# Statistics from the unnormalised first batch, modulation used by halves and quarters of the features, and four weight units in one pass over x

## The chip, the cores and the metric

The kernel runs on the 8 cores of one Trainium2 chip. The cores share no data: each computes 256 positions of both batches and reads what it needs from device memory. The metric is the device time of the slowest core in microseconds (us); before the change it is 503.21, the median of three runs (502.4 to 503.48). Differences under about 0.2% can't be told from no change.

## The reference

`x` is (2, 2048, 1024), `c` (2, 1024), `wmod` (1024, 6144), `W_gate` and `W_up` (2752, 1024), `W_down` (1024, 2752), all float32.

```python
mod = (silu(c) @ wmod).reshape(2, 6, 1, 1024)        # sa, ca, ga, sb, cb, gb
ga, gb = sign(g) * maximum(abs(g), 0.25)             # for each of the two gates
h = layernorm(x) * (1 + ca) + sa
q = transpose(h, (2, 0, 1))                          # feature, batch, position
prob = softmax(einsum('lnc,lmc->lnm', q, q) / sqrt(2048))
x = x + ga * (h + transpose(einsum('lnm,lmc->lnc', prob, q), (1, 2, 0)))
h = layernorm(x) * (1 + cb) + sb
x = x + gb * ((silu(h @ W_gate.T) * (h @ W_up.T)) @ W_down.T)
```

The attention is between the two batches, one 2x2 table of scores for each feature, and each score is a sum over all 2048 positions. So a feature's scores follow from five sums over positions of the normalised input (sum of each batch, sum of squares of each, sum of the products of the two) and from `sa` and `ca`.

## The kernel before

Every engine has its own instruction stream, written out by hand in the order in which it runs, with semaphore waits between them. Nothing is reordered by a planner. There are four stages.

**Statistics.** `x` comes as 16 pairs (`NPAIR`) of 128 positions of both batches, 1 MB each, into a ring of 8 buffers `xt` (`XRING`). For each pair VectorE (DVE) computes mean and variance (`statistics`, L473 and L476), ScalarE (ACT) the root (L346), DVE the reciprocal and the shift (`scales`, L486 and L489) and the normalised first batch (L494), ACT the normalised second batch (L353) and squares (L361), and GpSimd (POOL) the product of the batches (`cross`, L307) and the square of the first batch for five of the pairs (L302). TensorE (PE) adds up over positions (`sums`, L741 for sums and squares, L749 for products after each second pair). The two pairs that hold the core's own positions are pairs 4 and 5; PE turns them to features first, as they are (`x_f`) and normalised (`xhat_f`), with `turn_own` (L724), and ACT copies them out of PSUM with `keep_own` (L339).

**Modulation.** `wmod` comes in 12 parts of 512 columns, 2 MB each, through four buffers `wm`. PE multiplies a part (`modulate`, L762), the rows are copied (`keep_rows`, L390), turned to features (`turn_rows`, L773) and taken by DVE (`take`, L524). Parts 0 to 3 are `sa` and `ca`, 4 and 5 the gate `ga`, 6 to 9 `sb` and `cb`, 10 and 11 `gb`. The first four are multiplied between the pairs, after sums 5, 9, 13 and 15 (`AFTER_SUM`).

**Middle.** PE turns the sums to features (L814), DVE computes scores and coefficients for all 1024 features at once (L537 to L587, many small operations that wait for one another), with the gate in the coefficients. ACT computes `scaled` (L401), DVE and POOL add up `x_f` (L596, L602, L314), PE sums it over features (L787) and spreads the mean (L781), DVE centres (`xd`, L609), ACT squares (L408), then root, reciprocal (L622), spread, and `xn_part` (L624). The second modulation gives `x_raw` (L426 and L638), which is split into `x_hi` (L430) and `x_lo` (L619, L325).

**FFN.** The weights are 43 units of 128 rows (`NUNIT`), 0.5 MB each, in a ring of 5; each is split into `w_hi` by ACT (L414) and `w_lo` by DVE (L614, unit 1 by POOL, L318), and a product is three matmuls (hi with hi, hi with lo, lo with hi), so the first matrix needs 43 x 8 x 3 = 1032 matmuls of 512 columns. Units 0 and 1 (a tile is two units, gate and up) are multiplied while `x_hi` and `x_lo` come out feature block by feature block, in one pass over x (L864, L875, L876); the other tiles follow (L891 to L893). Then comes the down projection, 520 matmuls (L917 to L920), `x_f` is completed (L701) and stored. Parts 10 and 11 are multiplied by DVE during the FFN (`gb_products`); part 11 is loaded after unit 17.

Of the kernel before, what the change touches and what calls it, by code (L numbers as in the profile page):

```python
# [29 lines left out]
FIRST_OWN = 4  # L30
TURN_AHEAD = 2
XRING = 8
CROSS_RING = 4
POOL_SQUARES = (2, 5, 8, 11, 14)
# [3 lines left out]
NCOL = HALF // P  # L38
QP = 32
# [3 lines left out]
PART_COUNTS = (4, 2, 4, 2)  # L43
FIRST_PART = [sum(PART_COUNTS[:i]) for i in range(len(PART_COUNTS))]
NPART = sum(PART_COUNTS)
FIRST_G = FIRST_PART[3]
GB_SLOT = 2
AFTER_PAIR = (7, 12)
AFTER_SUM = (5, 9, 13, 15)
MAX_ROWS = max(PART_COUNTS) * NB  # L50
GB_AFTER_UNIT = 17
GB_TILES = (2, 9)
GB_ROWS, GB_KEPT, GB_TURNED, GB_TAKEN = 13, 14, 15, 16
# [3 lines left out]
W_RING = 5  # L57
NJ = NTILE // 2
# [3 lines left out]
POOL_TILES = (0, 1, 2, 4, 5, 6)  # L62
DVE_LO = (0, 2, 4, 6)
# [3 lines left out]
assert PART_COUNTS[3] * NB == NQUARTER  # L67
# [3 lines left out]
def build(nc, x, wmod, wgu, wgn, wdn, cT, eye, sel, out):  # L71
# [33 lines left out]

# [28 lines left out]
    rstd = [small(f"rstd{r}", [NB]) for r in range(2)]  # L134
    shift = [small(f"shift{r}", [1]) for r in range(2)]
# [5 lines left out]
    gate = small("gate", [2, NB, KD])  # L141
    gate_sign = small("gate_sign", [2, NB, KD])
# [3 lines left out]
    coef_pad = small("coef_pad", [3 * NB * KD + QP - 1])  # L146
    coef = coef_pad[:, 0:3 * NB * KD].rearrange("p (c n k) -> p c n k", c=3, n=NB)
# [4 lines left out]
    SUMS, ROWS, MEAN, VAR, RSTD = (0, 1), (3, 0, 5, 5), 7, 1, 6  # L152
# [55 lines left out]
    with block as block:  # L208
# [74 lines left out]
        def _(pool):  # L283
# [681 lines left out]
```

## Time and profile before

| | us |
|---|---|
| median of the runs | 503.21 |
| span of the profiled execution, core 7 | 495.2 |
| spans of the eight cores | 491.3 to 495.2 |
| last product of the batches added up on PE | 89.6 |
| centring of x on DVE begins | 115.8 |
| first matmul of the FFN | 130.3 |
| first matmul after the pass over x | 145.3 |
| last matmul | 491.7 |

The span runs from the first instruction to the last; 8.0 us of the median lie around it. The chain of waits is read in order of time, from left to right what released what. Times of PE in it are steps from one matmul to the next; in the timeline a duration goes to the end of the instruction, so operations that follow one another overlap there by some 0.08 us.

### The profile page before, as it was taken

Reading aid. Unit: us, or ns where it says so; the run is one execution under the profiler, and the core shown is the slowest. Engines: PE = TensorE matmul, PEld = TensorE weight load, DVE = VectorE, ACT = ScalarE, POOL = GpSimd, SP = SyncE. Lnnn points to the kernel's source line nnn. Section 1 sums busy time; section 2 is a strip of 40 time slices with the busy share of each in tenths; the row PEclk is TensorE's granted clock in tenths of the full one; section 3 lists DMA queues with packets and bytes.
Section 4 is the critical chain, followed back from the end, with each engine's and each line's share of the span. In section 5 each row is a group of like instructions: output and inputs, shape, how many; then the busy total and the mean of one; then the engine's idle time right before and its main releaser. Section 6 shows DMA issues by size and latency. Waiting matters only on the chain.

```text
span 495.2 us, 5897 instructions; the slowest of 8 cores (491.3 to 495.2 us)
## 1 busy us (share of the span) xinstructions
PE 448.2 (91%) x2424; PEld 330.0 (67%) x2424; DVE 248.0 (50%) x395; ACT 179.7 (36%) x228; POOL 66.7 (13%) x45
## 2 busy tenths in 40 slices
PE   0389588978689999999999999999999999999997
PEld 0134122443468888888888878888888777788775
DVE  2899999497973456614356643343425332322100
ACT  2598777364572322214333222232424121221100
POOL 1357677142320000000000000000000000000000
PEclk9999987997899999999999999999999999999999
DMA  7999999999522222273322224323006334234000
GB/s 219 342 334 338 338 334 345 332 336 337 196 82 90 85 87 85 85 255 120 135 85 86 85 85 145 143 92 130 35 1 234 102 115 135 73 129 138 21 23 21
DMA packets 14140, 78.59 MB, mean 159 GB/s; under 512 B 1824, under 2 KB 1952, under 8 KB 10528
## 3 DMA queue, kind: packets, MB, share of 16 engines
q1 hardware_dynamic: 14112, 78.21, 46.7%
q8 instruction: 19, 0.31, 0.2%
q14 instruction: 9, 0.07, 0.0%
HBM read 76.10 MB, written 2.10 MB: 158 GB/s over the span
## 4 chain that ended last, share of the span: by engine, by line
PE 75%; DVE 8%; ACT 1%; issue 1%; DVEq 0%; ACTq 0%
PE ps L891 15%; PE ps L893 15%; PE ps L892 15%; PE ps L920 8%; PE ps L917 8%; PE ps L919 8%; DVE x_f L596 2%; PE ps L741 1%; PE ps L762 1%; DVE x_raw L638 1%; DVE xd L624 1%; PE ps L773 1%; DVE xd L609 1%; DVE w_lo L614 1%; DVE bn L473 1%
## 5 line engine op out<-in xcount | busy, mean ns | idle before, releaser
L891 PE MATMUL ps<-x_hi,w_hi 128*128 128x512 f32 x328 | 127.9, 390 | 0.8 <-DVE w_lo L614 0.8
L893 PE MATMUL ps<-x_hi,w_lo 128*128 128x512 f32 x328 | 127.6, 389 | 0.0
L892 PE MATMUL ps<-x_lo,w_hi 128*128 128x512 f32 x328 | 127.6, 389 | 0.0
L614 DVE TENSOR_TENSOR w_lo<-w_raw,w_hi 128x1024 fp32r<-128x1024 f32 x42 | 51.4, 1230 | 68.6 <-ACT w_hi L414 68.0
L891 PEld LDWEIGHTS ps<-x_hi,w_hi 128*128 128x128 f32 x328 | 61.6, 188 | 14.7 <-DVE w_lo L614 1.2
L892 PEld LDWEIGHTS ps<-x_lo,w_hi 128*128 128x128 f32 x328 | 61.6, 188 | 12.8
L893 PEld LDWEIGHTS ps<-x_hi,w_lo 128*128 128x128 f32 x328 | 61.6, 188 | 12.7
L920 PE MATMUL ps<-h_hi,d_lo 128*128 128x512 f32 (+1 forms) x176 | 69.3, 394 | 0.0
L917 PE MATMUL ps<-h_hi,d_hi 128*128 128x512 f32 x176 | 69.2, 393 | 0.0
L414 ACT CAST w_hi<-w_raw 128x1024 fp32r<-128x1024 f32 x43 | 45.1, 1054 | 64.0 <-DMA w_raw<-wgu 63.6
L741 PE MATMUL ps<-xt,unit 128*32 128x512 f32 x128 | 37.7, 723 | 32.4 <-ACT sq L361 32.0
L919 PE MATMUL ps<-h_lo,d_hi 128*128 128x512 f32 x168 | 65.4, 389 | 0.0
L649 DVE TENSOR_TENSOR d_lo<-d_raw,d_hi 128x1408 fp32r<-128x1408 f32 x16 | 26.0, 1626 | 61.8 <-ACT d_hi L436 61.7
L441 ACT ACTIVATE h_raw<-ps 128x512 f32<-128x512 f32 (+1 forms) x22 | 13.2, 600 | 92.9 <-PE ps L893 92.9
L436 ACT CAST d_hi<-d_raw 128x1408 fp32r<-128x1408 f32 x16 | 22.0, 1377 | 67.7 <-DMA d_raw<-wdn 67.7
L473 DVE BATCH_NORM_STATS2 bn<-xt 128x6 f32<-128x512 f32 x64 | 39.6, 682 | 11.8 <-DMA xt<-x 10.5
L741 PEld LDWEIGHTS ps<-xt,unit 128*32 128x32 f32 x128 | 8.1, 123 | 54.2 <-issue 54.2
L676 DVE TENSOR_TENSOR h_raw<-ps,h_raw 128x512 f32<-128x512 f32 (+1 forms) x22 | 15.2, 692 | 57.4 <-ACT h_raw L441 57.4
L307 POOL TENSOR_TENSOR cross<-xt 128x1024 f32<-128x1024 f32 x16 | 38.9, 2433 | 33.2 <-ACT xt L353 24.8
L920 PEld LDWEIGHTS ps<-h_hi,d_lo 128*128 128x128 f32 (+1 forms) x176 | 33.0, 187 | 9.4 <-issue 2.8
L917 PEld LDWEIGHTS ps<-h_hi,d_hi 128*128 128x128 f32 x176 | 33.0, 188 | 8.3 <-issue 1.7
L741 PE MATMUL ps<-sq,unit 128*32 128x512 f32 x128 | 37.7, 725 | 0.0
(124 smaller groups left out, 414.5 us busy)
## 6 DMA issues: line engine op xcount, KB each, us to landing
wm<-wmod SPq DMA_DIRECT2D x12, 2048.0 KB, 18.7
w_raw<-wgu SPq DMA_DIRECT2D x42, 512.0 KB, 4.2
xt<-x SPq DMA_DIRECT2D x16, 1024.0 KB, 15.1
d_raw<-wdn SPq DMA_DIRECT2D x16, 704.0 KB, 4.8
out<-x_f SPq DMA_DIRECT2D x8, 256.0 KB, 4.3
w_raw<-wgn SPq DMA_DIRECT2D x1, 512.0 KB, 4.4
eye_t<-eye SPq DMA_DIRECT2D x1, 64.0 KB, 8.1
ct<-cT SPq DMA_DIRECT2D x1, 8.0 KB, 8.4
```

The source lines that it names most:

```text
L307: g.tensor_tensor(cross[i % CROSS_RING][:], xt[i % XRING][:, 0, :], xt[i % XRING][:, 1, :], ALU.mult).then_inc(cross_done, 1)
L414: s.copy(w_hi[m % W_RING][:], w_raw[m % W_RING][:]).then_inc(whi_done, 1)
L473: v.bn_stats(bn[i % 2][:, n, h, :], xt[i % XRING][:, n, h * HALF:(h + 1) * HALF]).then_inc(bn_done, 1)
L614: v.tensor_tensor(w_lo[m % W_RING][:], w_raw[m % W_RING][:], w_hi[m % W_RING][:].bitcast(F32), ALU.subtract).then_inc(w_done, 1)
L649: v.tensor_tensor(d_lo[u % D_RING][:], d_raw[u % D_RING][:], d_hi[u % D_RING][:].bitcast(F32), ALU.subtract).then_inc(d_done, 1)
L741: ins = mm(ps[q * QP:(q + 1) * QP, SUMS[h], :], to_row0, of[:, h * HALF:(h + 1) * HALF], start=i == 0, stop=i == NPAIR - 1 and (q + h) % 2 ...
L891: mm(bank, hi[:, w], x_hi[:, k, :], start=k == 0, stop=False)
L892: mm(bank, hi[:, w], x_lo[:, k, :], start=False, stop=False)
L893: ins = mm(bank, lo[:, w], x_hi[:, k, :], start=False, stop=k == KD - 1)
L917: mm(bank, hi[:, w], h_hi[:, t, :], start=t == 0, stop=False)
L919: mm(bank, hi[:, w], h_lo[:, t, :], start=False, stop=False)
L920: ins = mm(bank, lo[0:n, w], h_hi[0:n, t, :], start=False, stop=t == NTILE - 1)
```

## The change

Batches, pairs and matmul shapes stay. What changes:

- The first batch isn't normalised before it is added up. Mean and reciprocal of all pairs are kept in a table `pick`; PE uses its columns as weights (`sums`), so that the sum comes out normalised but for an offset, and ACT's square and PE's product sum apply scale and shift themselves. The offset is one more sum: 16 matmuls of one column with a 128x128 stationary operand `ones`, after the last pair. DVE keeps two operations of one element in place of one of one element and one of 1024.
- POOL squares the second batch of seven pairs (1, 3, ... 13) in place of the first batch of five, after the product of the pair.
- The core's own pairs are now the last two (14 and 15). `x_f` is turned after sums 11 and 12, `xhat_f` after all sums, when DVE has normalised these two pairs.
- No part of `wmod` is loaded or multiplied among the pairs. The parts are regrouped: 0 and 1 are `sa` and `ca` for the first half of the features, 2 and 3 for the second, 4 and 5 the halves of `ga`, 6 to 9 `sb` and `cb` by quarters, 10 and 11 `gb`. Scores and coefficients are computed twice, for one half each (`attention(0)`, `attention(1)`); the gate is applied last, to the whole attention result `att` (`residual`).
- Quarters 1 to 3 of `sb` and `cb` are multiplied inside the pass over x.
- The pass over x takes four units (0 to 3, `EARLY`) instead of two. POOL makes their `w_lo`; POOL no longer works on `x_f` or `x_lo`. Units 4 and 5 are loaded ahead, unit 5 in a sixth place (`SPARE`, used once), and ACT and DVE now work one unit further ahead: in tile t they split units 2t+6 and 2t+7, before 2t+5 and 2t+6.
- Part 10 is loaded after unit 8, behind a wait for the end of tile 2; part 11 after unit 21.

```diff
+POOL_SQUARES = (1, 3, 5, 7, 9, 11, 13)
+PART_COUNTS = (2, 2, 1, 1, 1, 1, 1, 1, 2)
...
 # sync
-            for j in range(len(AFTER_PAIR), FIRST_G):
+            for j in range(FIRST_PART[G_B]):
                 load_part(j)
...
+            sp.wait_ge(att_done, KD)
+            for q in range(1, NQ):
+                load_part(FIRST_PART[G_B + q])
+            load_w(EARLY)
...
             for m in range(SPARE + 1, NUNIT):
                 load_w(m)
+                if m == GB_AFTER_UNIT[0]:
+                    sp.wait_ge(tile_done, SPARE // 2 + 1)
+                if m in GB_AFTER_UNIT:
+                    load_part(FIRST_G + GB_AFTER_UNIT.index(m))
...
 # gpsimd
+            pool.wait_ge(x2_done, KD)
+            for m in range(EARLY):
+                pool.wait_ge(whi_done, m + 1)
+                g.tensor_tensor(w_lo[m][:], w_raw[m][:], w_hi[m][:].bitcast(F32), ALU.subtract).then_inc(w_lo_pool, 1)
...
 # scalar
                 root(i)
                 if i:
-                    each(i - 1)
-                if FIRST_OWN <= i + TURN_AHEAD < FIRST_OWN + OWN:
+                    normalise(i - 1)
+                    squares(i - 1)
+                if FIRST_OWN <= i + TURN_AHEAD < NPAIR:
                     keep_own(x_f, (i + TURN_AHEAD - FIRST_OWN) * PIECES)
...
+            keep_rows(0)
+            chances(0)
+            act.wait_ge(own_kept, OWN_PIECES)
+            for k in range(KH):
+                scaled(k)
+                if k == KH - 2:
+                    keep_rows(1)
+            chances(1)
...
 # vector
-                v.scalar_tensor_tensor(shift[i % 2][:], mv[i % 2][:, 1, 0:1], -1.0, rstd[i % 2][:, 1:2], ALU.mult, ALU.mult).then_inc(
-                    shift_done, 1)
...
+                for n in range(NB):
+                    ins = v.tensor_scalar(pick[:, i, 1 + 65 * n:2 + 65 * n], mv[i % 2][:, n, 0:1], pick[:, i, 33 + 32 * n:34 + 32 * n], -1.0,
+                                          ALU.mult, ALU.mult)
+                ins.then_inc(shift_done, 1)
...
 # tensor
+            for i in range(NPAIR):
+                mm(ps[:, 7, OFFSET:OFFSET + 1], ones[:], pick[:, i, 1:2], start=i == 0, stop=i == NPAIR - 1)
             pe.wait_ge(stats_kept, NHALF)
...
+            for i in range(OWN):
+                pe.wait_ge(xhat_own, i + 1)
+                turn_own((OWN + i) * PIECES)
+            modulate(0)
+            modulate(1)
             turn_rows(0)
...
             for k in range(KD + 1):
                 if k < KD:
                     pe.wait_ge(xhi_done, k + 1)
-                    for m in units_of(0):
+                    for m in range(EARLY):
                         mm(ps[:, m, :], w_hi[m][:, k * P:(k + 1) * P], x_hi[:, k, :], start=k == 0, stop=False)
+                q = k // KQ + 1
+                if q < NQ:
+                    if k % KQ == 0:
+                        modulate(FIRST_PART[G_B + q])
+                    else:
+                        turn_rows(G_B + q)
```

**ScalarE in the statistics, pairs 12 to 14.** `xt` is a pair (ring places 80 to 83 are pairs 12 to 15 after, 76 to 79 before), `std` its root. Before:

```order
L346 ACTIVATE std_131<-mv_129,eps_t 128x2 [waits rstd_done,mv_done]
L353 ACTIVATE xt_78<-xt_78,shift_134,rstd_132 128x1024 [waits shift_done]
L361 ACTIVATE sq_81<-xt_78 128x1024 [waits pair_summed,xhat_1]
L353 ACTIVATE xt_79<-xt_79,shift_135,rstd_133 128x1024 [waits shift_done]
L361 ACTIVATE sq_83<-xt_79 128x1024 [waits pair_summed,xhat_1]
L383 COPY stat_rows<-ps 128x512 [waits cross_summed]
```

After:

```order
L372 ACTIVATE xt_80<-xt_80,pick 128x1024 [waits shift_done]
L379 ACTIVATE sq_84<-xt_80,pick 128x1024 [waits pair_summed]
L383 ACTIVATE sq_85<-xt_80 128x1024 [waits xhat_1]
L358 COPY x_f<-ps 128x4x128 [waits own_turned] x4
L365 ACTIVATE std_141<-mv_139,eps_t 128x2 [waits rstd_done,mv_done]
L372 ACTIVATE xt_81<-xt_81,pick 128x1024 [waits shift_done]
L379 ACTIVATE sq_86<-xt_81,pick 128x1024 [waits pair_summed]
L358 COPY x_f<-ps 128x4x128 [waits own_turned] x4
```

The copies of `x_f`, which stood among pairs 1 to 3, now stand ahead of the normalisation of pairs 13 and 14.

**TensorE from the last product sum to the first turned modulation rows.** `cross` are products of the batches, `stat_rows` the sums, `mod_rows` the modulation's rows. Before:

```order
L749 MATMUL ps<-cross_86,unit 32x512 [waits cross_done]
L749 MATMUL ps<-cross_86,unit 32x512
L749 MATMUL ps<-cross_87,unit 32x512 x2
L762 MATMUL ps<-wm_56,silu_pad 32x512 [waits wm_loaded3]
L762 MATMUL ps<-wm_56,silu_pad 32x512 x7
L814 MATMUL ps<-sel_t,stat_rows 128x5 [waits stats_kept]
L814 MATMUL ps<-sel_t,stat_rows 128x5 x7
L773 MATMUL ps<-sel_t,mod_rows_90 128x8 [waits rows_kept]
L773 MATMUL ps<-sel_t,mod_rows_90 128x8 x3
```

After:

```order
L786 MATMUL ps<-cross_91,pick 32x512 x2
L851 MATMUL ps<-pick,ones 128x1 x16
L854 MATMUL ps<-sel_t,stat_rows 128x5 [waits stats_kept]
L854 MATMUL ps<-sel_t,stat_rows 128x5 x7
...
L763 MATMUL ps<-eye_t,xt_82 128x128 [waits own_kept,xhat_own]
...
L763 MATMUL ps<-eye_t,xt_83 128x128 [waits own_kept,xhat_own]
...
L802 MATMUL ps<-wm_53,silu_pad 32x512 [waits wm_loaded0]
L802 MATMUL ps<-wm_53,silu_pad 32x512 x7
L802 MATMUL ps<-wm_54,silu_pad 32x512 [waits wm_loaded1]
L802 MATMUL ps<-wm_54,silu_pad 32x512 x7
L815 MATMUL ps<-sel_t,mod_rows_96 128x4 [waits rows_kept]
```

The 16 offset matmuls, 32 transposes of the own pairs and the first two parts now stand between the last product sum and the first turned rows, in place of one part.

**The transfer queue (SP) around the first parts of `gb`.** `w_raw` are weight units, `wm` a part of `wmod`. Before, units 15 to 19 with part 11:

```order
L227 DMA w_raw_57<-wgu 128x1024 [waits tile_done]
L227 DMA w_raw_58<-wgu 128x1024 [waits tile_done]
L227 DMA w_raw_59<-wgu 128x1024 [waits tile_done]
L220 DMA wm_55<-wmod 128x4096 [waits gb_added]
L227 DMA w_raw_60<-wgu 128x1024 [waits tile_done]
```

After, units 6 to 9 with part 10:

```order
L245 DMA w_raw_58<-wgu 128x1024 [waits tile_done]
L245 DMA w_raw_59<-wgu 128x1024 [waits tile_done]
L245 DMA w_raw_60<-wgu 128x1024 [waits tile_done]
L238 DMA wm_55<-wmod 128x4096 [waits part_done,tile_done]
L245 DMA w_raw_61<-wgu 128x1024 [waits tile_done]
```

Part 10 stood behind unit 4 before the FFN; it now stands between units 8 and 9.

## Rows read from the trace of the kernel before

**Rows 1.** The page: the span
```profile
span 495.2 us, 5897 instructions; the slowest of 8 cores (491.3 to 495.2 us)
```
**Rows 2.** Windows: length, busy of PE, PEld, DVE, ACT, POOL; PEclk, DMA share, GB/s
```profile
12.00:90.00 78.00, 57.63 (x440) 20.26 (x444) 70.56 (x140) 57.17 (x75) 48.24 (x21) 0.91 1.00 337
131.00:132.00 1.00, 0.68 (x2) 0.41 (x2) 1.00 (x3) 1.00 (x2) 0.38 (x1) 0.50 0.27 115
145.30:491.70 346.40, 346.36 (x1520) 282.64 (x1520) 128.99 (x150) 87.70 (x100) 0.00 (x0) 1.00 0.30 103
```
**Rows 3.** Chain of waits in order of time: start, length, engine, tile, line
```profile
83.63 1.72 PE ps L762 x16
85.34 3.43 PE ps L741 x32
88.78 0.86 PE ps L749 x8
...
91.35 1.88 PE ps L814 x16
93.23 0.91 PE ps L773 x8
94.23 0.27 DVE mod L524 x2
...
98.42 0.70 DVE mod_rows L574
...
491.83 0.48 DVE x_f L701
```
**Rows 4.** Timeline of DVE in the statistics: start, duration, line, operation
```profile
42.97 1.43 DVE L489 SCALAR_TENSOR_TENSOR shift<-mv,rstd 128x1 f32<-128x1 f32 x1
...
45.21 2.47 DVE L473 BATCH_NORM_STATS2 bn<-xt 128x6 f32<-128x512 f32 x4
...
48.03 0.18 DVE L489 SCALAR_TENSOR_TENSOR shift<-mv,rstd 128x1 f32<-128x1 f32 x1
```
**Rows 5.** Timeline of POOL in the statistics
```profile
18.50 2.35 POOL L307 TENSOR_TENSOR cross<-xt 128x1024 f32<-128x1024 f32 x1 [15.66 <-ACT xt L353]
...
40.14 1.89 POOL L302 TENSOR_TENSOR sq<-xt 128x1024 f32<-128x1024 f32 x1 [0.82 <-DVE xt L494]
41.99 2.38 POOL L307 TENSOR_TENSOR cross<-xt 128x1024 f32<-128x1024 f32 x1
```
**Rows 6.** Timeline of ACT and PE in the statistics
```profile
41.17 1.99 PE L724 MATMUL ps<-eye_t,xt 128*128 128x128 f32 x16
...
43.78 0.33 ACT L346 ACTIVATE std<-mv,eps_t 128x2 f32<-128x2 f32 x1
44.43 1.24 ACT L353 ACTIVATE xt<-xt,shift,rstd 128x1024 f32<-128x1024 f32 x1 [0.32 <-DVE shift L489]
45.58 1.99 ACT L361 ACTIVATE sq<-xt 128x1024 f32<-128x1024 f32 x2
```
**Rows 7.** Timeline of the middle, all engines
```profile
99.76 0.17 DVE L583 TENSOR_TENSOR coef_pad<-tmp,tmp 128x16 f32<-128x16 f32 x1
...
101.76 8.02 ACT L401 ACTIVATE scaled<-xhat_f,coef_pad 128x256 f32<-128x256 f32 x16 [2.65 <-DVE coef_pad L587]
...
115.78 4.68 DVE L609 SCALAR_TENSOR_TENSOR xd<-ps,x_f 128x1024 f32<-128x1024 f32 x5
...
127.02 1.84 DVE L631 TENSOR_SCALAR cb<-mod 128x16 f32<-128x16 f32 x1
130.30 0.98 PE L864 MATMUL ps<-x_hi,w_hi 128*128 128x512 f32 x2 [3.61 <-ACT x_hi L430]
```
**Rows 8.** Operations on x_f: count, then ns min/median/max, first and last start
```profile
L596 DVE SCALAR_TENSOR_TENSOR x_f<-xhat_f,coef_pad,x_f x16: 472/478/1505, 101.8 to 113.4; 128x256 f32<-128x256 f32 x16
```
**Rows 9.** Timeline of SP and ACT around the load of part 11
```profile
211.32 0.43 SPq L220 DMA_DIRECT2D wm<-wmod  x1
...
223.60 1.05 ACT L414 CAST w_hi<-w_raw 128x1024 fp32r<-128x1024 f32 x1 [5.30 <-DMA w_raw<-wgu]
```

More of the change, by code:

```diff
@@ L212, in load_part @@
             def load_part(j):
-                before = [i for i in range(j) if slot_of(i) == slot_of(j)]
+                before = [i for i in range(j) if SLOT_OF_PART[i] == SLOT_OF_PART[j]]
                 if before:
@@ L582, in _, with take_halves @@
-            link(ins)
-            link(v.tensor_tensor(coef[:, 2], w2, w3, ALU.add))
-            take(1)
-            gate_of(0)
-            for i in range(3):
-                ins = v.tensor_tensor(coef[:, i], coef[:, i], gate[:, 0], ALU.mult)
-            ins.then_inc(coef_done, 1)
-            dve.wait_ge(coef_done, 1)
+                of = ps[:, TURNED[group], 0:NCOL * PART_COUNTS[group] * NB]
+                return of.rearrange(rows_first, i=parts, c=cols, n=NB)
+            def take_halves(group, first, h):
+                cols = columns_of(group, PART_COUNTS[group], NCOL, "p (c i n) -> p i n c")
+                for i in range(PART_COUNTS[group]):
+                    ins = v.tensor_copy(mod[:, first + i, :, half_of(h)], cols[:, i])
+                ins.then_inc(taken, 1)
+                dve.wait_ge(taken, group + 1)
@@ L590, in _, with residual @@
+            def residual(h):
+                for k in range(h * KH, (h + 1) * KH):
+                    for n in range(NB):
+                        ins = v.scalar_tensor_tensor(x_f[:, k, batch(n)], att[:, k, batch(n)], gate[:, 0, n, k:k + 1],
+                                                     x_f[:, k, batch(n)], ALU.mult, ALU.add)
+                    ins.then_inc(x2_done, 1)
             dve.wait_ge(own_kept, OWN_PIECES)
+            attention(0)
+            attention(1)
+            dve.wait_ge(att_done, KD)
@@ L629, in _ @@
             xn_part(0)
-            take(2)
-            v.tensor_scalar(cb1[:], mod[:, half + 1], 1.0, None, ALU.add).then_inc(mod_b_done, 1)
-            dve.wait_ge(mod_b_done, 1)
             for k in range(KD):
-                if 0 < k < KD - 1:
-                    xn_part(k + 1)
+                if k and k % KQ == 0:
+                    take_quarter(k // KQ)
+                    dve.wait_ge(mod_b_done, k // KQ + 1)
                 dve.wait_ge(xn_done, k + 1)
```

550 lines of the change are left out of this document (278 added, 272 removed).

## The prediction, made before the changed kernel ran

> **What bounds the kernel now.** Three views, in this order. The windows first: from 145.3 to 491.7 us TensorE (PE) is busy for 346.36 of 346.40 us at full granted clock [rows 2]. Nothing in that stretch waits, so it can only move as a whole. The question is when it begins. From 12 to 90 us no engine is full (VectorE, DVE, 70.6 of 78), and the DMA share is 1.00 at 337 GB/s. Then the chain of waits: it ends with PE's matmuls and 491.83 [rows 3], and ahead of 145.3 it goes through the statistics, DVE's small operations, the centring and the pass over x. Last the timeline, to see what paces the statistics. It isn't the transfers alone, since two parts of `wmod`, 2 MB each, travel among the pairs as well. It is DVE, which needs about 3.8 us for a pair and more when it is held: the one-element shift took 1.43 us, until 44.40, while GpSimd (POOL) ran a product until 44.37; where POOL had finished it took 0.18 [rows 4, 5]. So an operation of DVE with two SBUF inputs waits for the end of POOL's instruction.
>
> I follow three points: S, the end of the last product sum; X, the start of the centring; P, the first matmul of the pass over x. Before: S is 89.6 (88.78 + 0.86), X 115.8, P 130.3 [rows 3, 7]. The profiled execution has a span of 495.2 [rows 1]; the median is 8.0 more, and I add these 8.0 again.
>
> **1. Statistics, S from 89.6 to 78.0: 11.6 us gained.** All of x is in by about 54: 16.8 MB at 337 GB/s are 50 us [rows 2]. DVE loses its 1024-element operation. A pair now costs it the step from 45.21 to 48.03, 2.82, and two operations of one element with their ends, 0.3: 3.15 us [rows 4]. They have one SBUF tensor each, where the old shift had two, so I let them run at 0.18 beside POOL; the trace has no such operation, and being held is the first rival. The Trainium skill (SBUF — State Buffer, Who interferes with whom) says that a DVE operation with at most one SBUF input, outside the modes with two ports, doesn't contend with GpSimd; the trace agrees for the shift, which has two inputs and was held, and shows nothing of one input and one element. Without that sentence the bounds stay at 0.18 and 2.4 (a whole product of POOL).
>
> POOL is next. It does 16 products and 7 squares. A square followed by a product starts it 1.85 later, a product takes 2.34 by the same 0.04 of overlap [rows 5]: 50.4 us, from 18.5 on, with one gap of 0.9. The square of pair 11 ends at 18.5 + 0.9 + 12 x 2.34 + 6 x 1.85 = 58.6. Here a new wait begins, which costs more than POOL's length. ScalarE (ACT) copies the turned `x_f` of pair 14 ahead of the root of 14 and the normalisation of 13, and PE turns it only behind sums 11. So: sums 11 (1.7, half of 3.43) 60.3, products 0.9, 16 transposes 2.0 at 63.2, last copy 63.8, root 0.3, normalisation 1.2: 65.3 instead of 59.5 [rows 3, 6]. Queued behind on ACT: square of 13 (0.9) 66.2, four copies 68.2, root 68.5, normalisation 14 69.6, two squares (1.9) 71.5, normalisation 15 72.7, its squares 74.6. PE: sums 76.3, products 77.2. From 12 to 90 us the mean granted clock was 0.91 [rows 2], and PE now idles more: 0.8 for matmuls at half clock. S = 78.0. Bounds: 70.5 if the wait of ACT didn't count (POOL's end at 69.8 and 0.9 of PE), 81 if all these sums ran at 1.2 GHz.
>
> **2. From S to X, from 26.2 to 44.9: 18.7 lost.** Times from S. (a) 16 offset matmuls are 32 records of a 128x128 stationary operand with hardly any columns; the 16 records of L814 took 1.88, so 3.8. They can't be hidden, PE has them between the sums and the turn. The Trainium skill (TensorE: Matmul & The Clock Gate, Back-to-back issue gap) gives about 60 cycles for 1 to 64 columns, 25 ns at 2.4 GHz, by which 32 records would be an estimated 0.8, and the total 3.0 less; the row of L814 has 5 columns and 118 ns, and I take the row. (b) Turned sums 1.9. (c) 32 transposes of the normalised own pairs, 4.0, which before stood among the pairs. (d) Parts 0 and 1, 2 x 1.7, the copy 0.7, turned rows 0.9, ends and handing over 0.5. The first half's `sa`, `ca` are there at S + 15.2; before it was 94.23, S + 4.6 [rows 3, 6]. Here the whole gain of step 1 is gone. (e) Small operations: 94.23 to 99.76 less 0.6 for `mod_rows` is 4.9, and 0.2 to the end: 5.1 [rows 3, 7]. They cost nearly the same for half the features, since each only has 8 or 16 elements. (f) ACT, 8 of 16 operations of 8.02: 4.0, plus 0.5 for `keep_rows(1)` between, plus DVE's last two, 0.8: half 0 ends at 25.6. (g) Half 1 again: 5.1 + 0.2 + 4.0 + 0.8 = 10.1, at 35.7 (its rows are on time: parts 2 and 3 have long landed). (h) Gate of half 0, 1.1; `residual`, 8 operations at 0.39 (0.478 less the overlap of 0.085 [rows 8]), 3.1; gate 1.2; 3.1: 44.3. PE's mean follows the second gate by 1.0 to 2.0, copy 0.3, spread 0.9 to 1.9, so 43.4 to 45.4. X = S + 44.9, 122.9; ends 40.5 (offset 1, high clock) and 48. What is saved here: `x_f` is no longer shared with POOL, where single operations took up to 1.505 instead of 0.478 [rows 8]; that is in (h). Part 4 is loaded only when part 0 is done, S + 12, and lands by S + 20, before it is wanted at 25; no cost.
>
> **3. From X to P, from 14.5 to 11.4: 3.1 gained.** A part of 1.7 to 2.7 leaves the path between variance and spread, a `w_lo` of 1.2 leaves DVE. POOL makes four `w_lo` after the residual, 4 x 2.3, until X + 9.2, and DVE's `cb` (two-port by the row 127.02, 1.84, held [rows 7]) is due at X + 8.3: 1 us of hold stays. P = 134.3.
>
> **4. The pass, P to four units done, from 25.9 to 31.4: 5.5 lost.** Before, two units are done at 145.3 and two more 48 x 0.23 later, 156.3. Now 96 matmuls are 22.0; three parts inside at 1.7 and three turned rows at 0.9 add 7.7; the clock was 0.50 in 131 to 132 and the same idle stretch stands ahead, 1.8. Every x block has 12 matmuls, 2.7 us, against 1.6 of DVE, so PE is the bound. Quarter 3 is issued when quarter 1 is done, P + 4.5, and needed at P + 17; 12.3 us is what a part took with what stood behind it [rows 9]: just in time, 0 to 2. End E = 165.7.
>
> **5. After the pass: 4.1 lost.** Tile 2 needs the banks of tile 0, whose last matmul is 0.9 before E: silu 0.6, product 0.7, 0.2 of waits: 0.6. Unit 9 now stands behind part 10, which waits for tile 2: before, the unit behind part 11 reached ACT 12.3 after issue [rows 9], of which 1.6 are for another unit in front, so 10.7; then cast 1.05, `h_hi` 0.6, silu 0.6, DVE's `w_lo`, `h_lo` and product: 14.4 after a tile's end against 10.9 of a tile. Stall 3.5 (0 to 5). Queued behind the cast on ACT is silu of tile 2, for which PE waits before tile 4; in steady state ACT waits 3.6 for the load and is back by 7, within 10.9. Part 11 falls where two tiles are still ahead: nothing.
>
> **Sum.** -11.6 + 18.7 - 3.1 + 5.5 + 4.1 = +13.6 on 495.2 + 8.0: **516.8 us**. The time is paid in the serial stretch behind the statistics, whose work before stood in PE's idle time among the pairs.
>
> **Rivals.** *A: DVE is held by POOL all the same.* Against it: one tensor input; for it: `cb`, one input and 16 elements, was held. Two operations in place of one; the first slips in at the end of a product, the second waits out a square on odd pairs. Steps of 3.85 and 5.6 by turns, 4.7 a pair, S about 91.5: 530. *B: the statistics keep pace with x.* If POOL's pair took under 2.9 instead of 3.14 and the turned `x_f` were there on time, S would be the last pair at 54 plus 3.1, 1.2, 1.9, 2.6, about 63, and the rest equal: 502, faster. It decides at S = 64.5. For it: DMA share 1.00. Against it: POOL's 50.4 us and the order of ACT, both from rows. *C: the sums as in B only up to POOL's end, S = 70.5, and cheap offset matmuls:* 516.8 - 7.5 - 3 = 506. The change does what it says in all cases; the unnormalised sums can't be skipped.
>
> **How the numbers follow.** Forecast (510 to 523) 0.62; C and between (504.2 to 510) 0.12; A (above 523) 0.12; B or better (under 502.2) 0.10; within 0.2% of 503.2, which is what a measurement can't tell from no change, 0.04. The range takes in all of C and the lower third of A, and leaves out B and the rest of A, 0.18: 503 to 527. Faster 0.10, same 0.04, slower 0.86.
>
> **What would show it.** In the changed profile: the squares and products of POOL nearly without gaps; DVE's one-element operations at 0.1 to 0.2 (else A); ACT idle some 3 us before the copies of `x_f`, on PE; S at 78; 32 records of the offset at 3.8; `mod` taken 15 after S; two equal runs of small operations 10 apart; PE idle ahead of tile 4. I am wrong if S is under 65, or if PE's queue between S and the first turned rows takes under 10.

## The result, and the profile after

The changed kernel takes 548.36 us, the median of six runs (545.78 to 553.24), against 502.29 for the kernel before (six runs): the ratio is 1.088, 95% interval 1.0815 to 1.0944. (The ratio leaves out the runs in which one die was slower, four of the six, and so isn't the quotient of the two medians.) The forecast was 516.8, the range 503 to 527: the direction was right, but the loss is over three times the one forecast (46 us for 13.6).

The profiled execution took 545.78 with a span of 544.0. The page, and the chain of waits with its columns as in [rows 3]:

```profile
span 544.0 us, 5898 instructions; the slowest of 8 cores (533.4 to 544.0 us)
```

```profile
79.18 0.86 PE ps L786 x8
80.04 3.66 PE ps L851 x32
83.70 2.86 PE ps L854 x16
86.56 5.78 PE ps L763 x32
92.34 3.62 PE ps L802 x32
...
96.62 1.07 PE ps L815 x8
...
127.72 3.50 DVE xd L648 x3
...
139.58 2.04 PE ps L905 x4
...
174.43 0.50 PE ps L935
...
540.66 0.48 DVE x_f L740
```

S (end of the last product sum) is 80.0 (79.18 + 0.86), X (start of the centring) 127.7, P (first matmul of the pass) 139.6; tile 2 starts at 174.4. These answer to [rows 3, 7]. Laid beside the forecast (in us):

| stretch | forecast | measured | miss |
|---|---|---|---|
| to S | 78.0 | 80.0 | 2.0 |
| S to X | 44.9 | 47.7 | 2.8 |
| X to P | 11.4 | 11.9 | 0.5 |
| P to tile 2 | 31.4 + 0.6 | 34.9 | 2.9 |
| tile 2 to the last matmul | 335.5 + 3.5 | 366.2 | 27.2 |
| time outside the span | 8.0 | 1.8 | -6.2 |

So all but 8 us of a miss of 35 in the span lie behind the pass, where before nothing waited [rows 2]. Two windows of that stretch, columns as in [rows 2]: the whole, and a piece of it.

```profile
174.40:540.60 366.20, 347.25 (x1472) 281.46 (x1472) 123.06 (x147) 81.84 (x97) 0.00 (x0) 0.96 0.29 101
347.00:355.00 8.00, 8.00 (x32) 6.66 (x31) 3.02 (x4) 3.01 (x4) 0.00 (x0) 0.81 0.60 221
```

PE is busy for 347.25 of 366.20 us. The same 1472 matmuls take 335.5 where nothing waits (e4 below), so 19.0 us are waits and 11.8 are slower matmuls. These are of two kinds. Behind the waits the granted clock is 0.5 (the level of 1.2 GHz) and a matmul takes 0.43 us in place of 0.23. And in five stretches, 36.7 us together, it is 0.81, as from 347 to 355 above, and a matmul takes 0.26 us: an estimated 5 of the 11.8 us (36.7 x (1 - 0.227/0.262)). Those five don't follow the waits (the first, at 192.1, stands ahead of all but the 0.5 us before tile 2), all four cores of die 0 have such stretches and no core of die 1, and no other profile of this case has one. So they aren't put down to the change, and what set them off stays open. Core 7, on die 1, shows the stretch without them:

```profile
170.40:537.20 366.80, 344.72 (x1472) 279.12 (x1472) 123.24 (x147) 81.97 (x97) 0.00 (x0) 0.96 0.30 101
```

There 22.1 us are waits and 9.2 are matmuls at half clock; on core 3 it is 19.0 and some 7. PE's waits on core 3, summed by what ended them (total, times, longest) over the whole span:

```profile
PE ps L815 <- ACT mod_rows L407: 12.5, 4, 5.5
...
PE ps L942 <- DVE gb_sum L702: 9.0, 1, 9.0
PE ps L935 <- DVE h_raw L712: 4.9, 3, 3.4
```

Of the 12.5 us for turned rows (L815) only the longest wait, 5.5, behind tile 16, lies in the FFN; the other three are ahead of it. Of the 4.9, 0.5 is ahead of tile 2, 3.4 ahead of tile 4, and 1.0 near 280. L942 is PE's sum of the `gb` products behind tile 14. The timeline shows what holds it: tile 14 ends at 324.77, where SP issues the loads of units 33 and 34, and then (start, duration, engine, line)

```profile
328.11 1.04 ACT L437 CAST w_hi<-w_raw 128x1024 fp32r<-128x1024 f32 x1 [7.93 <-DMA w_raw<-wgu]
329.06 0.61 ACT L478 CAST h_hi<-h_raw 128x512 fp32r<-128x512 f32 x1
329.19 1.23 DVE L653 TENSOR_TENSOR w_lo<-w_raw,w_hi 128x1024 fp32r<-128x1024 f32 x1 [4.71 <-ACT w_hi L437]
...
330.93 2.73 DVE L702 SCALAR_TENSOR_TENSOR gb_sum<-wm,silu_pad,gb_sum 128x512 f32<-128x512 f32 x4
...
333.72 1.93 PE L942 MATMUL ps<-gb_sum,unit 128*32 128x512 f32 x8 [8.98 <-DVE gb_sum L702]
```

These `gb` products belong to DVE's step 13, but they run behind tile **14**. In step t ACT and DVE now split units 2t+6 and 2t+7. From step 2 on, unit 2t+7 takes the place of unit 2t+2, which is used in tile t+1. So each of these steps waits for the end of the *next* tile, and all that stands behind the split in its step (`h_hi`, `h_lo`, the `gb` products, the kept `gb` rows) is a tile late. Before, step t split units 2t+5 and 2t+6, whose places tile t itself frees. The change moved PE's sum from behind tile 13 to 14 along with DVE's tiles, and the slack between them was gone.

### The profile page after: what moved, and what is told of

Same layout as the page of the kernel before. It is cut to its first block, busy times and chain, and to the rows that moved or that the text cites. A ratio compares the mean times of both kernels' runs of the same rounds, so it can differ in the third digit from the quotient of the medians.

```text
span 544.0 us, 5898 instructions; the slowest of 8 cores (533.4 to 544.0 us)
## 1 busy us (share of the span) xinstructions
PE 473.4 (87%) x2432; PEld 349.4 (64%) x2432; DVE 224.5 (41%) x460; ACT 179.9 (33%) x234; POOL 63.2 (12%) x43
## 4 chain that ended last, share of the span: by engine, by line
PE 71%; DMA 7%; ACT 7%; DVE 6%; POOL 6%; issue 3%; SPq 0%; DVEq 0%; POOLq 0%; ACTq 0%
PE ps L935 12%; PE ps L936 12%; PE ps L937 12%; PE ps L964 8%; PE ps L961 8%; PE ps L963 7%; DMA w_raw<-wgu 5%; POOL cross L332 5%; PE ps L802 2%; DMA xt<-x 2%; PE ps L905 2%; ACT att L416 1%; PE ps L919 1%; PE ps L920 1%; PE ps L763 1%
## 5 line engine op out<-in xcount | busy, mean ns | idle before, releaser
L935 PE MATMUL ps<-x_hi,w_hi 128*128 128x512 f32 x312 | 125.5, 402 | 4.9 <-DVE h_raw L712 4.9
L936 PE MATMUL ps<-x_lo,w_hi 128*128 128x512 f32 x312 | 124.5, 399 | 0.0
L937 PE MATMUL ps<-x_hi,w_lo 128*128 128x512 f32 x312 | 124.3, 398 | 0.0
L653 DVE TENSOR_TENSOR w_lo<-w_raw,w_hi 128x1024 fp32r<-128x1024 f32 x39 | 47.4, 1220 | 139.9 <-ACT w_hi L437 139.9
L936 PEld LDWEIGHTS ps<-x_lo,w_hi 128*128 128x128 f32 x312 | 60.9, 195 | 12.5
L778 PE MATMUL ps<-xt,pick 128*32 128x512 f32 x128 | 36.2, 690 | 33.3 <-ACT sq L383 21.1
L778 PEld LDWEIGHTS ps<-xt,pick 128*32 128x32 f32 x128 | 8.6, 120 | 55.2 <-issue 51.0
L332 POOL TENSOR_TENSOR cross<-xt 128x1024 f32<-128x1024 f32 x16 | 37.8, 2372 | 22.7 <-ACT xt L372 22.7
L778 PE MATMUL ps<-sq,unit 128*32 128x512 f32 x128 | 36.0, 692 | 0.0
L963 PEld LDWEIGHTS ps<-h_lo,d_hi 128*128 128x128 f32 x168 | 31.8, 190 | 6.3
L802 PE MATMUL ps<-wm,silu_pad 128*32 128x512 f32 x160 | 23.5, 724 | 0.0
```

Of the source, the lines that this page charges most:

```text
L332: g.tensor_tensor(cross[i % CROSS_RING][:], xt[i % XRING][:, 0, :], xt[i % XRING][:, 1, :], ALU.mult).then_inc(cross_done, 1)
L653: v.tensor_tensor(w_lo[w_slot(m)][:], w_raw[w_slot(m)][:], w_hi[w_slot(m)][:].bitcast(F32), ALU.subtract).then_inc(w_done, 1)
L778: ins = mm(ps[q * QP:(q + 1) * QP, SUMS[h], :], rows, of[:, h * HALF:(h + 1) * HALF], start=i == 0, stop=i == NPAIR - 1 and (q + h) % 2 == 1)
L802: ins = mm(ps[q * QP:(q + 1) * QP, bank, :], silu_pad[:, k, start:start + QP], wm[SLOT_OF_PART[j]][:, k, :], start=j == first and k < NQUA ...
L935: mm(bank, hi[:, w], x_hi[:, k, :], start=k == 0, stop=False)
L936: mm(bank, hi[:, w], x_lo[:, k, :], start=False, stop=False)
```

## Experiments on the stretch behind the pass

Ratios are to the kernel before on the same chip, with 95% intervals; its median there is 497.1 to 498.8 us. The expectations are in us on the scale of the first comparison, where before is 502.3, so it is the ratios that can be compared. L, M and C are the three readings that the first expectation names: late steps, the 2 MB parts among the units, and a clock that falls of itself.

**Steps aligned.** In the loops of ACT and of DVE:

```diff
+    def units_after(t):
+        return [m for m in range(SPARE + 1, NUNIT) if w_tile_before(m) == t + 1]
...
-                for m in units_of(t):
-                    if m + SPARE + 1 < NUNIT:
-                        w_hi_cast(m + SPARE + 1)
+                for m in units_after(t):
+                    w_hi_cast(m)
```

> The changed kernel, but ACT and DVE split in step t of the FFN the units whose place tile t frees (6 and 7, 8 and 9, 10, then 2t+5 and 2t+6) in place of 2t+6 and 2t+7. Nothing else moves. Theory L (each step of the changed kernel waits for the end of the next tile, since unit 2t+7 takes the place of a unit of tile t+1; the sum of the gb products, the turned gb rows and part 11 stand behind such steps): PE's wait of 9.0 us behind tile 14, that of 5.5 behind tile 16 and the one of 1.0 near 280 go, with the half clock that follows them (about 6 to 9); the 4 us ahead of tile 4 stay: 545.8 - 22 = 524, between 521 and 530. Rival M (2 MB parts among the weight units hold the units): nothing of this changes, 543 to 548. Rival C (the clock falls in the FFN for another reason, and the waits are its effect or small): 530 to 536, with granted clock still 0.94 from 205 to 370 us.

Measured: 520.75 us, ratio 1.0444 (1.0427 to 1.0461), where the expected 524 is 1.043 of before. M (1.08 or more) and C (1.055 or more) fall. The waits of PE on `gb_sum` and behind tile 16 are gone; of the wait ahead of tile 4, 4.0 are left, as expected.

**Only PE's place changed.** `GB_ROWS, GB_KEPT, GB_TURNED, GB_TAKEN = 15, 15, 17, 17` in place of 14, 15, 16, 17.

> The changed kernel with the order of units as it is; only PE's sum of the gb products stands behind tile 15 in place of 14, and its turning of the gb rows behind tile 17 in place of 16. Theory L: the same steps stay late, but nobody waits for them at these two places: 9.0 + 5.5 us of PE's waits and the half clock behind them (some 5) go, 545.8 - 19 = 527, between 523 and 531; the stalls near 200 and 280 stay. Rival M: no change, 543 to 548. Rival C: 531 to 536.

Measured: 525.97, ratio 1.0544 (1.0517 to 1.057), expected 1.049. The two waits go; those ahead of tiles are 6.8 in all in place of 4.9. The late steps are harmless as long as nobody stands close behind them.

**Part 10 behind unit 10.** `GB_AFTER_UNIT = (10, 21)`.

> The changed kernel with part 10 behind unit 10 in place of unit 8, so that unit 9 doesn't stand behind the wait for tile 2. All theories agree on the 4 us ahead of tile 4, which go with 2 us of half clock: 545.8 - 6 = 540 (538 to 542) if that is all that the part costs (L). Rival M (the parts in the queue are the main cost): 530 or less.

Measured: 540.99, ratio 1.0849 (1.0832 to 1.0867). Expected was 1.075 by L and 1.055 or less by M. So the edit gave 1.5 us by the ratios, no more than the interval of the changed kernel's own ratio, and not 6: both expectations missed. The 3.4 ahead of tile 4 went, but part 11's 1.0 became 4.6. The chain there:

```profile
247.35 2.65 DVE gb_sum L702 x4
...
261.89 11.90 DMA w_raw<-wgu
273.81 1.05 ACT w_hi L437
...
277.37 0.50 PE ps L935
```

Part 11 waits for the products of step 7, which are a tile late, is issued at 259.85, and unit 22 stands behind it in the queue. So here the lateness and a part in the queue act together; M as the main cause falls, since with part 10 away from unit 9 the kernel is about as slow as it was.

**All of it.** Steps aligned, `GB_AFTER_UNIT = (10, 22)`.

> The first and the third together (steps aligned, part 10 behind unit 10), and part 11 behind unit 22 in place of 21. Theory L: PE never waits between the end of the pass over x and the last matmul, and these take the 335.4 us that they took before: the pass ends at 172, so the span is 172 + 335.4 + 3 = 511, the time 513 (511 to 516). What is left over 503 is then all from ahead of the FFN and the pass, for which I had forecast 8.9 to 9.5. Rival C (the clock falls in the FFN of itself): 520 to 526, granted clock under 0.98 from 205 to 500 us.

Measured: 515.26, ratio 1.0339 (1.0305 to 1.0372). The window from tile 2 to the last matmul:

```profile
174.90:510.50 335.60, 335.50 (x1472) 273.62 (x1472) 125.92 (x147) 85.36 (x97) 0.00 (x0) 1.00 0.32 111
```

PE never waits, the clock is 1.00: the half clock was an effect of the waits (C falls). These 335.6 us are 30.6 less than in the changed kernel, of which an estimated 5 are its stretches at 0.81; by the ratios, 1.088 and 1.034, the three edits give 27 us. What is left, 17 us, is all ahead of tile 2. The expected time, 513 of 502.3, is a ratio of 1.021 (to 1.027), and 1.034 lies above it: the FFN's length was as expected, but tile 2 starts at 174.9 and not at 172, and before, with a span of 495.2, had been reckoned as 503.

## Experiments ahead of the FFN

Points on the slowest core (us; S is the last product sum's start plus 0.6, T the first rows taken by DVE, tile the first matmul behind the pass, of tile 2, or of tile 1 in the kernels with two units in the pass):

| kernel | S | T | X | P | tile | ratio |
|---|---|---|---|---|---|---|
| before | 89.6 | 94.2 | 115.8 | 130.3 | 145.3 | 1 |
| e4_both | 79.0 | 98.3 | 128.2 | 140.1 | 174.9 | 1.034 |
| f1_rows_first | 80.6 | 96.4 | 129.1 | 140.1 | 174.2 | 1.034 |
| f2_idle_cover | 85.4 | 89.1 | 122.4 | 133.4 | 167.8 | 1.024 |
| f3_turn_early | 82.7 | 102.1 | 132.8 | 143.8 | 177.3 | 1.043 |
| f4_xf_on_dve | 76.5 | 94.3 | 124.2 | 136.0 | 170.9 | 1.027 |
| g1_combined | 80.0 | 84.8 | 119.1 | 130.9 | 165.7 | 1.019 |
| p1_pass_alone | 80.1 | 84.9 | 119.1 | 130.9 | 156.4 | 0.999 |
| h1_statistics_alone | 101.1 | 106.1 | 131.1 | 144.4 | 159.4 | 1.024 |
| h2_lag2 | 97.3 | 102.3 | 123.9 | 137.2 | 152.2 | 1.015 |
| h3_parts_late | 96.5 | 101.5 | 131.1 | 144.4 | 159.4 | 1.028 |
| h4_own_last | 87.9 | 93.0 | 120.2 | 133.5 | 148.5 | 1.006 |
| h5_own_last_parts | 89.3 | 94.8 | 122.8 | 137.4 | 152.4 | 1.014 |
| h6_shift_one_input | 86.9 | 91.4 | 116.6 | 129.9 | 145.0 | 0.998 |

**f1: turned rows ahead of the transposes.**

```diff
-            for i in range(OWN):
-                pe.wait_ge(xhat_own, i + 1)
-                turn_own((OWN + i) * PIECES)
             modulate(0)
             modulate(1)
             turn_rows(0)
+            for i in range(OWN):
+                pe.wait_ge(xhat_own, i + 1)
+                turn_own((OWN + i) * PIECES)
```

> Base is the kernel of e4_both (ratio 1.034 to before). The first two parts and their turned rows stand ahead of the 32 transposes of the normalised own pairs, whose copies ACT makes before and behind the exponential; so DVE's small operations lie beside the transposes. Theory Q (what stands in PE's queue between the last sum and the first turned rows costs its full length, 5.8 us for the transposes, less what then is late for the first scaled operation): S to the first taken rows falls by 5.8, the attention by 4 to 5, ratio 1.025 (1.022 to 1.029). Rival (ACT's copies hold the exponential, or DVE's small operations were late for another reason): gain under 2 us, ratio above 1.030.

Ratio 1.0341 (1.0314 to 1.0369): nothing gained, as the rival had it, though for a reason that it doesn't name. T is 15.8 behind S where it was 19.3, and the chain shows where that went:

```profile
95.24 1.05 PE ps L815 x8
96.29 0.51 PE ps L763 x4
96.82 2.06 ACT xhat_f L361 x4
...
101.59 1.89 PE ps L829 x64
103.47 3.48 PE ps L802 x32
106.97 0.59 ACT mod_rows L407
107.56 1.00 ACT att L416 x2
```

The rows of the second half, copied by ACT between its `scaled`, need parts 2 and 3, and these stand behind the same transposes in PE's queue. The order within this full queue was worth nothing.

**f2: work taken out of it.** As f1, the offset product of a pair right after its sums, and `modulate(0)`, `modulate(1)` after sums 13 and 14.

> As f1_rows_first, and the first two parts are multiplied after sums 13 and 14, where PE waits for ACT, each offset product right after its pair's sums. Theory Q: another 3.6 for the parts and 3.7 to 4.7 for the offset leave the path, nothing is late since both parts have landed by 67 us: 8 us less than f1_rows_first, ratio 1.009 (1.005 to 1.014). Rival: they delay the sums of pairs 14 and 15 by as much, gain under 4, ratio above 1.017.

Ratio 1.0238 (1.0199 to 1.0276), 5 us less than f1 where 8 were expected by theory Q and under 4 by the rival. X is 6.7 earlier. S is 4.8 later than in f1: of some 8 us put among the pairs (two parts of 1.75 and 16 offset products of 0.3), more than half delayed the last sums, for PE's waits there were shorter than its new work.

**f3 and f4: ACT's wait for the turned x_f.** f3 sets `TURN_AHEAD = 3`; f4 has DVE copy these pieces instead:

```diff
-                if FIRST_OWN <= i + TURN_AHEAD < NPAIR:
-                    keep_own(x_f, (i + TURN_AHEAD - FIRST_OWN) * PIECES)
...
+            for i in range(OWN):
+                if i:
+                    scales(NPAIR - 1)
+                for done in range(i * PIECES, (i + 1) * PIECES):
+                    dve.wait_ge(own_turned, done + 1)
+                    view, of = own_piece(x_f, done)
+                    v.tensor_copy(view, of).then_inc(own_kept, 1)
```

> Base is the kernel of e4_both; TURN_AHEAD is 3 in place of 1, so x_f of pairs 14 and 15 is turned after sums 9 and 10 and copied two pairs earlier. Theory W (ACT's wait for these copies sets S, as in step 1 of the forecast: S = 79 to 80 where POOL alone gives 70.5): S falls by 4 to 6, ratio 1.024 (1.021 to 1.027). Rival P (POOL's 50 us set S, the wait costs nothing): S falls by under 1.5, ratio above 1.030. Rival X (pair 14 isn't there yet at that time and PE stalls): S rises.

> Base is the kernel of e4_both (ratio 1.034 to before). DVE, not ACT, copies the turned x_f of pairs 14 and 15, behind its one-element operations of these pairs. f3 only moved ACT's wait for PE to an earlier pair, this takes it away. Theory W (ACT's wait for the turned x_f and its eight copies set S): normalisations 13 to 15 start 4 to 6 us earlier, S at 73 to 76 in place of 79, ratio 1.024 (1.020 to 1.028). Rival P (POOL alone, or the squares on ACT, set S): S 77.5 or later, ratio above 1.029.

f3: 1.0426 (1.0405 to 1.0447), S 3.7 later; the wait only moved to pair 12, since the turn stands behind sums 9 there: ACT idles 5.0 us ahead of these copies (at 59.9), 1.8 in the changed kernel. Theory W had expected a gain here, and missed. f4: 1.0273 (1.0244 to 1.0302), S 2.5 and X 4.0 earlier. So the new wait that step 1 named is real, worth about 3 us; it isn't the 7.5 that stood between 78.0 and the bound 70.5. What stands in its place shows in f4 from where POOL's square of pair 11 ends to S:

```profile
60.70:76.50 15.80, 15.80 (x137) 6.66 (x137) 8.90 (x21) 10.91 (x12) 11.14 (x5) 1.00 1.01 343
```

PE is busy for all of it at full clock. Its own queue (the sums of pairs 11 to 15, their products, 32 transposes of `x_f`) sets S then, which the bound by POOL's end left out.

**g1: all three together.**

> The three edits ahead of the FFN together on the base of e4_both: rows before transposes, the first two parts and the offset in PE's waits among the last pairs, x_f copied by DVE. f2 gave 1.024 and f4 3.3 us (S 76.5 in place of 79). Theory Q: the two add, ratio 1.017 (1.013 to 1.021). Rival: with ACT's wait gone PE has no idle time there for the parts, which then delay sums 14 and 15: ratio 1.022 or above.

Ratio 1.0194 (1.0174 to 1.0213), inside the expected 1.013 to 1.021. P is now 130.9, as before (130.3), and the kernel is still 2% slower: the rest is the pass.

**p1: the pass without its parts.** From g1, the loads, products and turned rows of parts 7 to 9 are left out.

> Base is the kernel of g1_combined (ratio 1.019), in which the first matmul of the pass starts at 130.9, as before (130.3), and four units are done at 165.7 where the kernel before would be at 156.3. Left out: the loads, matmuls and turned rows of parts 7 to 9 (the sb and cb of features 256 to 1023); quarter 0's values stand in for them, DVE copies as many. Theory P (the three parts and turned rows inside the pass cost their whole length, since PE is its bound): 34.8 falls to 24 to 26, ratio 1.000 (0.996 to 1.003), the same as before. Rival E (four units in one pass cost it, by DVE's or ACT's pace for a feature block, or by a low clock): 31 or more, ratio above 1.011.

Ratio 0.9985 (0.9968 to 1.0002). P to tile 2 falls from 34.8 to 25.5. The kernel leaves out the `sb` and `cb` of three quarters of the features, so it shows a price and is no version to use. Four units in a pass cost nothing, the parts inside cost their whole 9.3 us.

**h1 to h5: the statistics alone, put into the kernel before.** h1 takes over the table `pick`, the weights, POOL's squares and the offset (among the pairs); the normalised own pairs 4 and 5 are turned three pairs behind their sums, in h2 two. h3 is h2 with `AFTER_PAIR = (7,)`, `AFTER_SUM = (5, 13, 14, 15)`.

> The kernel before with nothing of the change but its statistics: the unnormalised first batch, the pick table, POOL's squares of the second batch of pairs 1, 3 to 13, the offset products (each after its pair's sums). Own pairs 4 and 5, parts among the pairs, attention, pass and FFN as before. Theory G (the statistics are a gain of their own, which the rest of the change loses): S falls from 88 to 90 to 74 to 78, as in the changed kernel, everything behind it keeps its length: 11 to 14 us less than before, ratio 0.975 (0.970 to 0.980). Rival T (with two parts among the pairs the transfers, done at 66, or PE, which has 4 parts and 32 transposes there, are the bound): S 84 or later, ratio 0.988 to 1.0.

> The kernel before with the statistics of the change, as h1_statistics_alone, but the normalised own pairs are turned two pairs behind their sums, in place of three: in h1 the loads of pairs 12 and 13 (their places are those of pairs 4 and 5) were issued at 59 where before has 44 to 50, and everything in the queue behind them came 9 to 16 us late, ga's parts too. Theory G: S at 76 to 80, the first rows taken at 82 to 86 (94.2 before); then part 9, of which 37.8 MB must be in at 337 GB/s, by 115.3, bounds the gain at 9: ratio 0.983 (0.978 to 0.989). Rival T (the own pairs or the transfers hold it in any such arrangement): S 86 or later, ratio 0.995 or above.

> As h2_lag2, but only part 0 travels among the pairs; parts 1, 2, 3 come behind x and are multiplied after sums 13, 14, 15. x is in by 60 in place of 66, S at 73 to 77, but part 3 still lands at 78, so that the first rows are taken at 82 to 84. Theory G with the transfers as the bound: the same as h2_lag2 within 2 us, ratio 0.981 (0.975 to 0.987). Rival (only S counts): 4 us better than h2_lag2.

All are slower than before, where theory G had expected 0.975 to 0.983 (and h1's rival no more than 1.0): 1.0239 (1.0209 to 1.027), 1.0154 (1.0129 to 1.0179), 1.0278 (1.0256 to 1.0301). DVE and SP in h2:

```profile
45.42 2.43 DVE L500 TENSOR_SCALAR xt<-xt,pick 128x1024 f32<-128x1024 f32 x1 [5.50 <-PE ps L744]
```

```profile
23.82 31.07 SPq L249 DMA_DIRECT2D xt<-x  x5
54.94 0.42 SPq L221 DMA_DIRECT2D wm<-wmod  x1
63.15 1.51 SPq L249 DMA_DIRECT2D xt<-x  x3
```

A pair whose first batch is summed raw can be normalised only when its sums and product are done. DVE waits 5.5 us for that, and pairs 12 and 13, which take the same places, are issued at 54.6 and 63.2, 11 to 14 us later than before (43.3 and 49.6 there). In h3, expected within 2 us of h2, S is 0.8 earlier but a part of `wmod` lands only at 109.1, and the chain to X runs through it: 6 us slower than h2. Putting the own pairs last is what keeps the loads of these statistics flowing, and then their 32 transposes stand behind S. h4 and h5 do this in the kernel before:

> The kernel before with the statistics of the change and its own pairs last (14, 15): x_f copied by DVE, the normalised own pairs turned behind the first turned rows and beside DVE's small operations, the offset among the pairs; part 0 among the pairs, parts 1 to 3 after sums 13 to 15. Attention, gate, pass and FFN as before. Theory R (h1 and h2 lost because the own pairs 4 and 5, normalised late, held their places in the ring and so the queue): no gap in the loads, S at 73 to 77, first rows taken at 82 to 84 (bound by part 3, in at 78), centring at 108 to 112, ratio 0.989 (0.982 to 0.994). Rival T (the transposes behind S, 6 us, and the offset eat what S gains): ratio 0.997 to 1.005.

> As h4_own_last, with parts 0 and 1 among the pairs as before (after pairs 7 and 12, multiplied after sums 5, 9, 13, 15). x is in by 66 in place of 60: S at 77 to 80, first rows taken at 83 to 85, ratio within 0.004 of h4's. Rival (x's arrival counts more than the parts'): slower than h4 by 3 us or more.

h4: 1.0064 (1.0049 to 1.008), just above the range of rival T; h5: 1.0137 (1.0123 to 1.0152), 3.6 us more, as its rival had it. The loads flow again (all of x is issued by 53.9), but S is 87.9, not 73 to 77. PE works without a gap, as the window and the chain show:

```profile
72.40:87.90 15.50, 15.50 (x136) 5.83 (x135) 5.56 (x11) 6.86 (x6) 4.75 (x2) 1.00 0.99 336
```

```profile
72.46 1.85 PE ps L748 x16
...
74.63 1.94 PE ps L733 x16
...
79.59 1.85 PE ps L769 x16
...
87.05 0.86 PE ps L756 x8
```

L748 are sums, L733 the turned own pairs, L769 the parts, L756 products. By its mechanism rival T held: what DVE saves, PE can't take up at the end, where the own pairs' transposes now are.

**h6: the held operation by itself.** In the kernel before:

```diff
-                v.scalar_tensor_tensor(shift[i % 2][:], mv[i % 2][:, 1, 0:1], -1.0, rstd[i % 2][:, 1:2], ALU.mult, ALU.mult)
+                v.tensor_scalar(shift[i % 2][:], mv[i % 2][:, 1, 0:1], rstd[i % 2][:, 1:2], -1.0, ALU.mult, ALU.mult)
```

> The kernel before, but the one-element shift is a tensor_scalar with the reciprocal as its scalar, so that it has one SBUF tensor in place of two. Theory D (an operation with one tensor and one element isn't held by POOL, as the 32 of the changed kernel, 202 to 216 ns each, suggest): all 16 take under 0.3 us where before one took 2.25; DVE's 1024-element operation behind it is held in its place, so S gains at most 2 us, ratio 0.998 (0.994 to 1.001). Rival: it is held as before, times to 2.2 us, ratio 1.

The operation before, then in h6, and the one behind it in h6:

```profile
L489 DVE SCALAR_TENSOR_TENSOR shift<-mv,rstd x16: 159/180/2254, 16.9 to 80.2; 128x1 f32<-128x1 f32 x16
```

```profile
L489 DVE TENSOR_SCALAR shift<-mv,rstd x16: 214/215/215, 15.9 to 77.8; 128x1 f32<-128x1 f32 x16
```

```profile
L494 DVE TENSOR_SCALAR xt<-xt,mv,rstd x16: 803/805/2282, 16.0 to 77.9; 128x1024 f32<-128x1024 f32 x16
```

Ratio 0.9984 (0.9974 to 0.9995), ahead of both kernels by less than the 0.2% that can't be told from no change. S is 2.7 earlier, X isn't. The chain shows what comes next:

```profile
63.63 31.76 DMA wm<-wmod
...
95.43 2.54 PE ps L762 x16
97.97 2.13 PE ps L787 x40
100.11 1.00 PE ps L773 x8
```

Part 5, the gate's, lands at 95.4, and PE waits 2.2 us for it; before, it waits 0.2 for a part there. So before, the statistics were already within 3 us of the transfers behind them, and by these rows a gain in S beyond that needs the parts moved too.

## Why the prediction was wrong, step by step

- **Step 5, "After the pass: 4.1 lost", failed.** It measured 31 (the 0.6 ahead of tile 2 as forecast, and 30.7 behind it, of which an estimated 5 are the stretches at 0.81). Of it the 3.5 ahead of tile 4 was right (3.4, and about 1.3 of half clock that I left out). "Part 11 falls where two tiles are still ahead: nothing" was wrong: it waits for products that are a tile late (1.0 here, 4.6 in e3). Two waits were missed altogether, 9.0 and 5.5, because I worked the new order of units out for one case, unit 9, and not for what stands behind the split in each step. That these waits are the cause is shown by e1, e2 and e4. Of the signs that the prediction named only the last, PE idle ahead of tile 4, looked behind the pass, so the others could come out, or nearly, and the time still be wrong.
- **The clock was left out of step 5.** Waits of 19.0 us took some 7 more as matmuls at 0.43 instead of 0.23 us (9.2 for 22.1 on core 7).
- **Step 1** (S 78.0, measured 80.0): POOL's square of pair 11 ends at 60.4, forecast 58.6, since three gaps of about 1 us stand where one was reckoned; that is most of the 2 us. The wait for the turned `x_f` is there:

```profile
63.98 2.05 ACT L358 COPY x_f<-ps 128x512 f32<-128x512 f32 x4 [1.79 <-PE ps L763]
```

  Its worth was put too high (7.5; f4: S 2.5 earlier), because the bound without it left PE's queue out.
- **Rival A fell**: the 32 one-element operations took

```profile
L517 DVE TENSOR_SCALAR pick<-mv,pick x32: 202/209/216, 16.3 to 71.0; 128x1 f32<-128x1 f32 x32
```

  each, beside a POOL that hardly rested, and h6 shows the same in the other kernel. The Trainium skill (SBUF — State Buffer, Who interferes with whom) says that a DVE operation with at most one SBUF input, outside the modes with two ports, doesn't contend with GpSimd; these rows agree.
- **Rivals B and C fell**: S is 80.0, far from 64.5 and 70.5, and the offset products weren't cheap (3.66).
- **Step 2** (44.9, measured 47.7): the offset took 3.66 for 3.8. (By the about 60 cycles of the Trainium skill, TensorE: Matmul & The Clock Gate, Back-to-back issue gap, it would be an estimated 0.8; the row decides against it here.) The turned sums took 2.86 for 1.9 and the transposes 5.78 for 4.0, at half clock, and the granted clock fell while PE had no wait at all:

```profile
80.00:84.20 4.20, 4.20 (x41) 4.20 (x38) 0.79 (x2) 0.59 (x1) 0.00 (x0) 1.00 0.19 78
84.20:91.00 6.80, 6.80 (x34) 6.80 (x34) 0.43 (x2) 2.38 (x5) 0.00 (x0) 0.50 0.00 0
```

  What PE did before it fell were the 16 offset products of one column (32 records). In e4 the clock is again 0.50 behind them (83.2 to 90.0). Where they are spread among the pairs it is 1.00 in f2 (86.2 to 92.0), but 0.50 in g1 (84.0 to 88.0). So these 2.8 us weren't a wait's doing; whether they were the offset's isn't shown.
- **Steps 3 and 4** were right to 0.5 and 2.9; the first part inside the pass took 3.57, not 1.7, at half clock.
- **The 8.0 outside the span** were 1.8, and in the profiles of all 17 runs here the difference is 1.7 to 2.0. So the profiled execution of before was by all signs some 6 us faster than its median; its own time isn't on record. This error hid 6 us of the others.

What stays open: whether S can be brought below the 76.5 of f4, that is, which of PE's products between 60.7 and 76.5 could run earlier. It wasn't tried. Open too is what held one die at a clock of 0.81.

## What to carry to other kernels

When a ring gets another place, or work is moved a step ahead, write down for every step which tile frees the place of each load it waits for, and then what stands behind that wait on the same engine: a load that needs the next tile makes the whole step a tile late, and it costs nothing until somebody with no slack waits for one of the small things at its end. Work that stands in an engine's idle time is free only there: products of `wmod` that stood among the pairs, where PE was busy for 57.6 of 78 us [rows 2], cost their full length inside a pass that this engine bounds. A wait taken away in one place is worth as much as the next transfer or queue behind it allows, so look for that one first.

## What the runs showed of the hardware

- A `TENSOR_SCALAR` of one element with one SBUF tensor isn't held by POOL (202 to 216 ns in 48 cases, `after` and h6), while the `SCALAR_TENSOR_TENSOR` with two that does the same took up to 2.25 us, and the 128x1024 `TENSOR_SCALAR` with one tensor is held too (up to 2.28 us). A part of the saving passed to that next operation, and S gained 2.7 us.
- Behind a wait of 3.4 us in the FFN the matmuls ran at 0.43 us instead of 0.23 until the clock was granted in full again. In all, a wait cost about 1.4 times its length: 31.3 for 22.1 on core 7, and in e3, which has no stretch at 0.81, 28.3 for 20.4.
- The granted clock also fell to half where PE had no wait: during 80.0 to 84.2 PE was busy throughout, nearly all of it with 16 products of one column on a 128x128 stationary operand, and from 84.2 to 91.0, still busy throughout, it was granted 0.50.
- On the four cores of one die the granted clock stood at 0.81 for 30 to 37 us of the execution, and matmuls took 0.26 us; the other die had none of it.
